# Layer norm before the scores taken from a turned copy of x, and query parts side by side in one product

## The diff under test

The host hands in a second copy of x, turned within each tile. From batch 1 on, this copy is loaded (xt_in) and normed in place by DVE with two passes over 128x1024 elements; mean and inverse root, which then vary along the free axis, come from a load (spread) of 2 KB to all 128 partitions, made from a small array in memory (stat_s) to which they are stored first. The rows of x are still loaded for the moments. Only batch 0 is still turned by TensorE. Loads, moments and roots are taken one batch earlier than before. The high and low parts of the queries lie side by side (q_pair); for the second half of the context one matmul of 256 columns takes both with the high part of the context, into two halves of a bank that are added once at the end, where before two matmuls of 128 columns did. The gate has two banks instead of one, and the scores have four instead of three.

```diff
--- before.py
+++ after.py
...
-        xn = sb("xn", [P, 2, 2, DIM], F32)
+        xt_in = sb("xt_in", [P, 2, 2, KC, P], F32)
+        spread = sb("spread", [P, 2, 4 * P], F32)
+        first_rows = xt_in[:, 0, :, :, :].rearrange("p q c t -> p q (c t)")
...
-        q_hi, q_lo = low.take([H, S]), low.take([H, S])
+        q_pair = low.take([H, 2, S])
+        q_hi, q_lo = (q_pair[:, :, p, :] for p in range(2))
...
-        s_ps = pb("s_ps", [P, 3, DIM])
-        t_ps = pb("t_ps", [P, 2, DIM])
+        s_ps = pb("s_ps", [P, 4, DIM])
+        diagonal = s_ps[:, 2:4, :].rearrange("p b (h r s) -> p (b h) r s", h=2, r=2)
         q_ps = pb("q_ps", [P, 2, DIM])
-        w_ps = pb("w_ps", [P, DIM])
+        w_ps = pb("w_ps", [P, 2, DIM])
...
 
+            sp.dma_start(ct_in[:, 0, :, :], io["ct_batch"](0)).then_inc(ct_loaded[0], 16)
+            sp.dma_start(gates[:, 0:2], io["gates"]).then_inc(gates_loaded, 16)
+            sp.dma_start(x_in[:, 1, :, :], io["x_batch"](1)).then_inc(x_loaded[1], 16)
+
             def step(b, k):
 
-                if not (isinstance(b, int) and b == 0):
-                    wait(sp, xn_ready, b - 1)
-                    sp.dma_start(x_in[:, k, :, :], io["x_batch"](b)).then_inc(x_loaded[k], 16)
-                wait(sp, ct_low, b - 1)
-                sp.dma_start(ct_in[:, k, :, :], io["ct_batch"](b)).then_inc(ct_loaded[k], 16)
                 if isinstance(b, int) and b == 0:
-                    sp.dma_start(gates[:, 0:2], io["gates"]).then_inc(gates_loaded, 16)
-                if isinstance(b, int) and b == 1:
+                    return
+                wait(sp, xt_low, 2 * b - 2)
+                sp.dma_start(xt_in[:, k, :, :, :], io["x_turned"](b)).then_inc(xt_loaded[k], 16)
+                if is_between(b, 0, B - 1):
+                    if isinstance(b, int) and b == 1:
+                        sp.wait_ge(xn_ready, 1)
+                    wait(sp, var_ready, b)
+                    sp.dma_start(x_in[:, 1 - k, :, :], io["x_batch"](b + 1)).then_inc(x_loaded[1 - k], 16)
+                if not (isinstance(b, int) and b == 1):
+                    wait(sp, ct_low, b - 2)
+                    sp.dma_start(ct_in[:, 1 - k, :, :], io["ct_batch"](b - 1)).then_inc(ct_loaded[1 - k], 16)
+                wait(sp, rstd_ready, b)
+                sp.dma_start(io["stat_store"](b), mv[:, k, :, :].rearrange("p q m -> p (q m)")).then_inc(stat_stored[k], 16)
+                sp.wait_ge(stat_stored[k], (b + k) * 8)
+                wait(sp, xn_ready, b - 1)
+                sp.dma_start(spread[:, k, :], io["stat_spread"](b)).then_inc(spread_loaded[k], 16)
+                if isinstance(b, int) and b == 2:
...
                     sp.dma_start(decay[:, :, :], io["decay"]).then_inc(decay_loaded, 16)
...
+            sp.wait_ge(ct_low, B - 2)
+            sp.dma_start(ct_in[:, (B - 1) % 2, :, :], io["ct_batch"](B - 1)).then_inc(ct_loaded[(B - 1) % 2], 16)
...
+                    if isinstance(b, int) and b == 0:
+                        act.wait_ge(xt_made, q + 1)
+                        source = bank(w_ps, q).rearrange("p (k t) -> p k t", k=KC)
+                    else:
+                        act.wait_ge(xn_ready, b + 1)
+                        source = xt_in[:, k, q, :, :]
                     wait(act, gate_made, 2 * b - 2)
-                    act.activation(xt_hi[:, k, q, :, :], bank(t_ps, q).rearrange("p (k t) -> p k t", k=KC),
-                                   ACT.Copy).then_inc(xt_high, 1)
+                    act.activation(xt_hi[:, k, q, :, :], source, ACT.Copy).then_inc(xt_high, 1)
...
-                act.activation(w_out[:, q, :], w_ps[:, :], ACT.Relu).then_inc(gate_relu, 1)
+                act.activation(w_out[:, q, :], w_ps[:, q, :], ACT.Relu).then_inc(gate_relu, 1)
...
-                    xt_high_part(b + 1, 1 - k)
                     ct_high_part(b + 1, 1 - k)
-                if is_between(b, 0, B - 2):
-                    root(b + 2, k)
-                if isinstance(b, int) and b == B - 1:
-                    gate_out(B - 2, 1)
-                else:
...
+                dve.wait_ge(sd_ready, 1)
+                dve.reciprocal(mv[:, 0, :, 1], sd[:, 0, :]).then_inc(chain, 1)
+                dve.wait_ge(chain, 2)
+                for q in range(2):
+                    ins = dve.tensor_scalar(first_rows[:, q, :], x_in[:, 0, q, :], mv[:, 0, q, 0:1],
+                                            mv[:, 0, q, 1:2], ALU.subtract, ALU.mult)
+                ins.then_inc(xn_ready, 1)
+
+            def root_inverse(b, k):
+
+                dve.wait_ge(sd_ready, b + 1)
+                dve.reciprocal(mv[:, k, :, 1], sd[:, k, :]).then_inc(rstd_ready, 1)
+
             def normalise(b, k, n):
-                dve.wait_ge(sd_ready, b + 1)
-                dve.reciprocal(rstd[:, k, :], sd[:, k, :]).then_inc(chain, 1)
-                dve.wait_ge(chain, n + 2)
-                wait(dve, xt_made, 2 * b - 2)
-                for q in range(2):
-                    ins = dve.tensor_scalar(xn[:, k, q, :], x_in[:, k, q, :], mv[:, k, q, 0:1],
-                                            rstd[:, k, q:q + 1], ALU.subtract, ALU.mult)
-                ins.then_inc(xn_ready, 1)
+
+                dve.wait_ge(spread_loaded[k], (b + k) * 8)
+                dve.wait_ge(xt_loaded[k], (b + k) * 8)
+                turned = xt_in[:, k, :, :, :]
+                mean, scale = (spread[:, k, :].rearrange("p (t q m) -> p q m t", q=2, m=2)[:, :, m, :]
+                               .unsqueeze(2).to_broadcast([P, 2, KC, P]) for m in range(2))
+                dve.tensor_tensor(turned, turned, mean, ALU.subtract).then_inc(chain, 1)
+                wait_alone(dve, chain, n + 1, passed)
+                dve.tensor_tensor(turned, turned, scale, ALU.mult).then_inc(xn_ready, 1)
 
             def xt_low_part(b, k):
                 for q in range(2):
                     dve.wait_ge(xt_high, 2 * b + q + 1)
-                    dve.tensor_tensor(xt_lo[:, k, q, :, :], bank(t_ps, q).rearrange("p (k t) -> p k t", k=KC),
+                    at_start = isinstance(b, int) and b == 0
+                    source = bank(w_ps, q).rearrange("p (k t) -> p k t", k=KC) if at_start else xt_in[:, k, q, :, :]
+                    dve.tensor_tensor(xt_lo[:, k, q, :, :], source,
                                       xt_hi[:, k, q, :, :].bitcast(F32), ALU.subtract).then_inc(xt_low, 1)
 
             def ct_low_part(b, k):
@@ -369,34 +414,37 @@
                                   ALU.subtract).then_inc(ct_low, 1)
 
             moments(0, 0, 0)
-            normalise(0, 0, 0)
+            normalise_rows()
             dve.wait_ge(g_high, 1)
             dve.tensor_tensor(g_lo[:, :, :], bank(q_ps, 0).rearrange("p (h d) -> p h d", h=H),
                               g_hi[:, :, :].bitcast(F32), ALU.subtract).then_inc(g_split, 1)
             xt_low_part(0, 0)
             moments(1, 1, 2)
-            normalise(1, 1, 2)
+            root_inverse(1, 1)
+            moments(2, 0, 3)
             dve.wait_ge(wg_high, 1)
             dve.tensor_tensor(wg_lo[:, :, :], wg_in[:, :, :], wg_hi[:, :, :].bitcast(F32),
                               ALU.subtract).then_inc(wg_split, 1)
             ct_low_part(0, 0)
+            normalise(1, 1, 4)
+            root_inverse(2, 0)
 
             def step(b, k):
 
-                at_start = isinstance(b, int) and b == 0
-                if is_between(b, 0, B - 2) and not at_start:
-                    moments(b + 2, k, 2 * b + 4)
+                if is_between(b, 0, B - 1):
+                    xt_low_part(b + 1, 1 - k)
                 for i in range(2):
                     dve.wait_ge(q_high, 2 * b + i + 1)
                     dve.tensor_tensor(q_lo[:, 2 * i:2 * i + 2, :], bank(q_ps, i).rearrange("p (h s) -> p h s", h=2),
                                       q_hi[:, 2 * i:2 * i + 2, :].bitcast(F32), ALU.subtract).then_inc(q_low, 1)
                 if is_between(b, 0, B - 1):
-                    xt_low_part(b + 1, 1 - k)
                     ct_low_part(b + 1, 1 - k)
-                if at_start:
-                    moments(b + 2, k, 2 * b + 4)
+                if is_between(b, 0, B - 3):
+                    moments(b + 3, 1 - k, 2 * b + 5)
                 if is_between(b, 0, B - 2):
-                    normalise(b + 2, k, 2 * b + 4)
+                    normalise(b + 2, k, 2 * b + (6 if is_between(b, 0, B - 3) else 5))
+                if is_between(b, 0, B - 3):
+                    root_inverse(b + 3, 1 - k)
                 if isinstance(b, int) and b == B - 4:
                     dve.wait_ge(wo_high, 1)
                     dve.tensor_tensor(keep["wo_lo"][:, :, :], wg_in[:, :, :], keep["wo_hi"][:, :, :].bitcast(F32),
@@ -414,6 +462,11 @@
             links[0] = 2 * B
 
             dve.wait_ge(decay_loaded, 16)
+            dve.wait_ge(s_added, B)
+            dve.tensor_copy(masked_part(2), diagonal[:, :, 0, :]).then_inc(chain, 1)
+            links[0] += 1
```

(89 more changed lines are left out.)

## The program it belongs to

```python
x = x + jnp.tanh(g_xattn[0]) * _L0_xattn_ref(_layernorm(x, axis=-1), ctx_2048, ctx_2048, ...)
...
Q = jnp.einsum('bshd,hde->bshe', xh, Wh)          # xh: normed x, 4 heads of 128
K = jnp.einsum('bshd,hde->bshe', kh, Wh)          # kh: the context
scores = jnp.einsum('bshe,bthe->bhst', Q, K) / jnp.sqrt(jnp.float32(hd))
Dn = _decay_masks(h, s)                           # zero above the diagonal
A = jnp.maximum(jnp.abs((scores * Dn[None]).sum(axis=0)), 1.0)   # summed over the 16 batches
...
W = jax.nn.relu(x @ wg_w)                         # the gate, from normed x
```

## The kernel as it stood

| before | |
|---|---|
| median of 3 runs (lowest, highest) | 1092.35 us (1089.69, 1092.59) |
| profiled execution, its own time | 1091.25 us |
| span of the profiled execution | 1089.4 us |
| busy: PE, DVE, ACT, POOL | 1036.3, 576.5, 480.0, 577.0 us |
| 0 to 25 us: PE, DVE busy; granted clock; GB/s | 14.30, 17.12 us; 0.73; 357 |
| 25 to 50 us: the same | 23.11, 16.94 us; 1.00; 400 |
| 50 to 100 us: the same | 50.00, 34.40 us; 1.00; 300 |
| 100 to 150 us: the same | 50.00, 37.79 us; 1.00; 309 |
| 150 to 200 us: the same | 45.99, 29.29 us; 1.00; 175 |
| last score product of the stage starts | 185.7 us |
| POOL's wait ahead of the mix stage's first split | 25.5 us |

### Profiler output for the unedited kernel

The page is one execution under the profiler, slowest core; times in us unless marked ns, Lnnn a source line. Parts: engine busy times, 40 slices in busy tenths (PEclk is TensorE's granted clock), DMA queues, the critical chain, the costliest instruction groups (busy, mean ns, idle before and its releaser), DMA issues.

```text
span 1089.4 us, 21089 instructions
## 1 busy us (share of the span) xinstructions
PE 1036.3 (95%) x6586; PEld 935.6 (86%) x6586; DVE 576.5 (53%) x1092; ACT 480.0 (44%) x922; POOL 577.0 (53%) x533
## 2 busy tenths in 40 slices
PE   6999999799999998898999999999999999999995
PEld 4899988798899997788999999898888888888884
DVE  7767765367777776476555555443333333333331
ACT  3343445454565554344444444334434434444442
POOL 7889883567666766107776000125455455455442
PEclk7999999899999999699999999999999999999998
DMA  9989983458667759835589998758888888875654
GB/s 357 383 302 302 312 294 125 167 203 289 243 236 270 250 209 383 302 121 186 184 267 298 329 326 310 252 169 195 211 209 211 218 202 197 215 170 101 105 97 59
DMA packets 102675, 252.21 MB, mean 232 GB/s; under 512 B 13088, under 2 KB 21920, under 8 KB 101824
## 3 DMA queue, kind: packets, MB, share of 16 engines
q1 hardware_dynamic: 65760, 160.97, 43.7%
q0 software_dynamic: 24864, 64.46, 25.1%
q10 hardware_dynamic: 11968, 25.69, 6.6%
HBM read 146.34 MB, written 104.73 MB: 230 GB/s over the span
## 4 chain that ended last, share of the span: by engine, by line
PE 52%; DVE 2%; issue 1%; ACT 1%; DMA 0%; POOL 0%; POOLq 0%; DVEq 0%; ACTq 0%
PE mm_ps L1558 17%; PE mm_ps L1497 13%; PE mm_ps L1573 10%; PE mm_ps L1509 7%; PE x_ps L1525 3%; PE h_ps L1532 2%; DMA out_dram<-pair,slots 0%; DVE h L1348 0%; ACT L1149 0%; DVE experts_f L1327 0%; DVE a_split L1358 0%; DVE ring L1375 0%; ACT a_split L1158 0%; ACT ring L1169 0%; POOL out_dram L1474 0%
## 5 line engine op out<-in xcount | busy, mean ns | idle before, releaser
L1558 PE MATMUL mm_ps<-ring,xt 128*128 x1136 | 195.1, 324 | 0.0
L1497 PEld LDWEIGHTS mm_ps<-xt,ring 128*128 128x128 f32 x1408 | 183.8, 193 | 10.1 <-issue 1.8
L1558 PEld LDWEIGHTS mm_ps<-ring,xt 128*128 128x128 f32 x1136 | 185.8, 188 | 7.4 <-issue 1.9
L1497 PE MATMUL mm_ps<-xt,ring 128*128 128x256 f32 x1408 | 186.2, 285 | 1.3 <-PEq L552 0.8
L1380 DVE SCALAR_TENSOR_TENSOR h<-silu,mm_ps 128x352 f32<-128x352 f32 x71 | 37.0, 521 | 231.1 <-ACT silu L1182 231.1
L929 PE MATMUL y_ps<-ring 128*128 128x512 f32 x384 | 120.9, 428 | 2.9 <-DVE ring L819 2.7
L1573 PE MATMUL mm_ps<-ring,ht_split 128*128 (+1 forms) x426 | 117.7, 411 | 3.8 <-issue 0.7
L1509 PE MATMUL mm_ps<-ring,a_split 128*128 128x512 f32 x352 | 98.5, 398 | 4.7 <-DVE a_split L1358 3.5
L1474 POOL DMA_INDIRECT out_dram<-pair,slots x36 | 57.3, 1592 | 85.5 <-ACT pair L1200 58.4
L1573 PEld LDWEIGHTS mm_ps<-ring,ht_split 128*128 128x128 f32 (+1 forms) x426 | 75.8, 188 | 30.4 <-issue 18.4
L1462 POOL DMA_INDIRECT pair<-xn_s,slots x36 | 35.9, 997 | 121.6 <-issue 105.8
(11 more groups left out here) (188 smaller groups left out, 1911.0 us busy)
## 6 DMA issues: line engine op xcount, KB each, us to landing
ring<-expert_s SPq DMA_DIRECT2D x36, 640.0 KB, 5.7
x_in<-x_dram SPq DMA_DIRECT2D x32, 512.0 KB, 5.6
xt_s<-xt_split SPq DMA_DIRECT2D x32, 512.0 KB, 2.9
xt<-xt_s SPq DMA_DIRECT2D x32, 512.0 KB, 6.1
ring<-shared_s SPq DMA_DIRECT2D x4, 2112.0 KB, 10.1
pair<-gu_dram SPq DMA_DIRECT2D x24, 352.0 KB, 4.6
ct_in<-ctx_t_dram SPq DMA_DIRECT2D x16, 512.0 KB, 6.4
c_in<-ctx_dram SPq DMA_DIRECT2D x16, 512.0 KB, 4.2
```

The costliest lines, as they stand in the source:

```text
L1497: mm = pe.matmul(gu_shared(k, side), ring[:, at:at + P], xt[b % 2][:, :, p, c * P:(c + 1) * P], start=(c == 0 and p == 0), stop=(c == KC - ...
L1558: mm = pe.matmul(gu_routed(k, side), xt[k][:, 0, p, c * P:(c + 1) * P], ring[:, bass.ds(r * EXW + at, INT)], start=(c == 0 and p == 0), st ...
```

## Measured

Run time went up by 6.3%.

| | before | after |
|---|---|---|
| median (lowest, highest), 4 runs each | 1091.34 us (1089.69, 1092.59) | 1161.29 us (1153.6, 1163.08) |
| profiled execution: own time, span | 1091.25, 1089.4 us | 1161.56, 1159.4 us |
| mean granted TensorE clock | 0.976 | 0.945 |
| first and last score product start | 24.9, 185.7 us | 31.0, 254.4 us |

The ratio is 1.0628 (95% interval 1.0578 to 1.0679): 70 us slower. All of it lies in the scores stage. From the last score product to the end the spans have 903.7 us before and 905.0 us after. The stage loses 6.1 us ahead of its first score product, and the 15 steps after that take 14.9 us each instead of 10.7.

A forecast was written before the change was run, and what follows sets the result against it. The loop through memory was to bound the scores stage: 13 batches at about 10.9 us instead of 10.59 lose 4 us, the last gain 3 us, the start costs 3 to 5 us; sum plus 4 us, 1096 us, range 1080 to 1112.

The forecast's parts named there:

- the loop through memory: Scores stage: normalising, inverse root, store, landing and spread load wait on each other, so their length, about 10.8 us, bounds the period.
- TensorE saves about 1.3 us of 10.59 us per batch and stops being the limit: Scores stage: without eight transposes and with 20 score products for 24, TensorE alone needs about 9.3 us per batch.
- the 0.48 that I took by share: Score products on TensorE: 24 become 20, saving by share 0.48 us of 2.86 us per batch.
- The store: Tiny store of the moments to memory: 2.5 us to land, estimated from the 2.7 us of a 256 KB load.
- The spread: Load of 256 KB to all partitions: 4.9 us to land, as a gate store of that size takes.
- The normalising with the reciprocal: DVE's two passes at 1604 ns each, 3.2 us, and 3.4 us with the reciprocal.
- The landings lengthen a little: DMA queues in the scores stage: 0.75 MB more per batch should lengthen landings, so a batch takes about 10.9 us.
- The last batches, free of GpSimd's traffic, gain 1.2 us each: End of the scores stage, after GpSimd's weights: the last two or three batches gain 1.2 us each, 3 us.
- The start costs 3 to 5 us: Start of the scores stage: batch 1 needs a whole round trip in full queues before its product, costing 3 to 5 us.
- Added traffic is a side matter: DMA queues: 0.75 MB more per batch on 309 GB/s between 100 and 150 us only lengthens landings; no separate cost.

## Looking back

### Why the prediction was right in direction and wrong in size

The prediction was 1096 us, 4 us slower, with a range of 1080 to 1112 us; the kernel took 1161.3 us, 70 us slower. It gave slower a chance of one half, so the direction is little to its credit. The mechanism that it named, the loop through memory, is the right one; the price that it put on it is not.

The main cause of the outcome is the round trip of the moments through memory, which every batch waits for: mean and inverse root are stored, and a second load (the spread load) brings them back to all partitions. When the spread load read constants instead and waited for no store, at the same bytes, the kernel took 1126.1 us instead of 1161.3: 35 us, half of the loss. The other half is not one thing. Reading mean and scale as neighbouring elements, with the round trip cut, brought another 12 us (1113.8 us).

What is left, 22 us above before, stays open. The added transfers, put into the kernel before with nothing using them, brought it to 1111.1 us, 20 us more. But the two are alike in size only. In that run it was the rows of x that came late: DVE waited 42.7 us for them, 12.8 before. With round trip and stride gone it was the context: DVE waited 35.0 us for its high part, 0.0 before, and 6.9 us for the rows of x. The changed kernel issues the context's load behind the turned x and the next rows of x, and no run put it back ahead of them, so how much of the 22 us is this order and how much the bytes is not known.

Point by point:

- *TensorE saves about 1.3 us of 10.59 us per batch and stops being the limit.* It stopped being the limit, and the saving is 1.1 us. The eight transposes are gone, and at full clock the score products take 2.37 us up to the start of the gate behind them instead of 2.69: 0.32 us, not the 0.48 that I took by share. The rows, the first two of the kernel before and the last two of the kernel after:

```profile
101.30 2.86 PE L507 MATMUL s_ps<-ring 128*128 128x256 f32 x24
103.99 2.96 PE L472 MATMUL w_ps<-ring 128*128 128x512 f32 x12
...
208.73 0.59 PE L555 MATMUL s_ps<-ring 128*128 128x256 f32 x3
...
211.10 3.00 PE L524 MATMUL w_ps<-ring 128*128 128x512 f32 x12
```

None of it shows in the time. Even with round trip and stride both gone the kernel stayed 1.9% above before.
- *A loop of normalising, inverse root, store and spread load sets the period, 10.8 us.* The loop was the right one: DVE stood waiting for the spread load in every one of 15 batches. But it measured 15.23 us. This is the step that failed, in all three of its sizes. The store: 2.5 us predicted, from a load of 256 KB at the very start when the queues were empty; 4.76 us measured. The spread: 4.9 us, taken from a gate store of the same size; 5.67 us. The normalising with the reciprocal: 3.4 us, taken from a pass over contiguous operands; 4.54 us. The stored rows hold four values per row of x, so mean and scale are read at every fourth element, and such a pass takes 2.03 us where GpSimd is idle, against 1.23 us for the same size read in line. With 4.4 us too little per turn, 14 turns are 62 us of the 65 by which the forecast missed.
- The Trainium skill's page "SBUF — State Buffer", section "Door 1: The DMA port swizzle", says that lines are 16 bytes and that each access to a new line pays. Every fourth fp32 is a new line each time. The trace agrees that such a read pays: 2.03 us against 1.225 us once the elements are neighbours, both with GpSimd idle. No run tried another stride, so that the line is the reason is not shown here.
- *The landings lengthen a little.* They did, but not as a fixed price. Made earlier by DVE, the store stood behind 1.5 MB of loads and landed in 9.0 us instead of 4.3, and the kernel gained 8 us where 40 were to be had on paper. With DVE's passes 24 us cheaper in sum it gained 7, and with store and spread load on ACT's queue 3, the last two within the noise of the runs. The queue gives back as landing time what DVE saves, since it issues the next loads, and behind them the next store, only after the last landing. The wait of that queue alone is worth about 13 us, shown by adding it back to the kernel without the round trip (1139.0 us instead of 1126.1), and the dependence of DVE on the data the other 22 or so.
- The Trainium skill's page "DMA: Bandwidth & Descriptors", section "Anatomy of one DMA — SWDGE (gpsimd) path", puts a fixed cost of some 2 us on a transfer, most of it the receipt of the write. That section is on transfers that GpSimd issues; this store is issued by SyncE. The shortest landing of the 2 KB store here was 1.4 us, below that figure, and the median 4.3 us. So at most 1.4 us of the 4.3 can be fixed, and the larger part came with the loaded queues.
- *The last batches, free of GpSimd's traffic, gain 1.2 us each.* They did not. The last three turns of the loop took 10.9, 11.5 and 11.9 us, still longer than the 10.59 us of a batch before.
- *The start costs 3 to 5 us.* The first score product came 6.1 us late, but the turns of the loop behind it cost more: 18.3, 24.9 and 18.2 us. In the longest one the store of 2 KB, issued behind constants of the later stages and three loads, took 12.8 us to land.
- *Added traffic is a side matter.* I gave it no term of its own beyond a slightly longer loop. Put alone into the kernel before it costs 20 us, nearly all ahead of 100 us, where the DMA share is 0.96 to 1.04. I had seen 309 GB/s in the quiet middle and not priced the first 50 us, which already ran at 357 and 400 GB/s.

The clock fell where TensorE had gaps: the granted share was 0.74 between 50 and 100 us, with PE busy 33.3 of 50 us, and 1.00 before the change, with PE full. Behind a gap of 5.67 us one batch's score products took 4.1 us (from 109.37 us on) at a granted share of 0.53, near the lower of the two levels, 1.2 GHz, instead of 2.37 us at the upper one, 2.4 GHz. No link of the loop is TensorE's, and DVE waited only 0.6 us for the high parts of the queries, so I take this cost to be small; no run measures it.

### What to carry to other kernels

A value that goes out to memory and comes back is a latency in a ring. Write down the ring, the closed chain of waits that each batch passes, with the landing times of small transfers in the busiest stretch, not in an empty one. Ask how many steps ahead the round trip is started; if that is less than its length, the engines that were freed stay idle. Look for what else stands in that ring: a queue that waits for a landing also holds back every load behind it (about 13 us here), and a shorter link elsewhere can be given back as a longer landing (9.0 us instead of 4.3 here).

Replacing work of the full engine by transfers needs room in the worst window of the queues, not in the average one, and the order in which one queue issues its loads decides which of them comes late. And when the broadcast operand of an elementwise pass comes back from memory, lay it out so that the innermost dimension is contiguous.

### What was not expected of the hardware

- A 2 KB store of 16-byte pieces took from 1.4 to 12.8 us to land; behind 1.5 MB of loads on its own queue 9.0 us in the median, and 5.9 us on ACT's queue, which held only gate stores and the spread load of the batch before.
- An fp32 pass over 128x1024 elements takes 2.03 us with one operand read at every fourth element, and 1.225 us with neighbouring ones, in place or not.
- With GpSimd at work a pass of two SBUF operands stretched further, from 2.0 to 3.3 us in single cases (the one from 119.06 us on in the kernel after). No run takes GpSimd's work away alone, so the cause is not shown.
